# Two elementwise steps of the entmax starting bound, from VectorE to GpSimd

## The diff under test

For each quad the multiplication by 1/n and the subtraction from n ** -0.5 go to GpSimd; the scan (running mean) and the minimum stay on VectorE, each now behind a wait on GpSimd's semaphore, and GpSimd waits for VectorE's top_step before each of its two. Each of the four is an entry of its own, so the table can put others between them. The tables of all engines are written anew, VectorE's with four entries more a step (37 for 33).

```diff
@@ -1127,20 +1128,39 @@
         for j in range(2):
             dve.max(out=self.top[:, 2 * pair + j, :], in_=self.ps[:, self.bank("scores", s, pair), j * MEM:(j + 1) * MEM])\
                .then_inc(self.top_step, 1)
-        if pair % 2 == 0:
-            return
-        quad, heads = number // 2, slice(2 * pair - 2, 2 * pair + 2)
-        each = lambda a: a[:, :].unsqueeze(1).to_broadcast([P, 4, TOP])
+
+    def quad_of(self, s, quad):
+        return s * self.QUADS + quad, slice(4 * quad, 4 * quad + 4)
+
+    def each(self, a):
+        return a[:, :].unsqueeze(1).to_broadcast([P, 4, TOP])
+
+    def pool_shares(self, pool, s, quad):
+
+        number, heads = self.quad_of(s, quad)
+        pool.wait_ge(self.top_step, 5 * number + 4)
+        pool.tensor_tensor(self.top[:, heads, :], self.top[:, heads, :], self.each(self.g.top_share), ALU.mult).then_inc(self.shared, 1)
+
+    def dve_running(self, dve, s, quad):
+
+        number, heads = self.quad_of(s, quad)
         flat = lambda a: a.rearrange("p h n -> p (h n)")
-        dve.wait_ge(self.top_step, 7 * quad + 4)
-        dve.tensor_tensor(self.top[:, heads, :], self.top[:, heads, :], each(self.g.top_share), ALU.mult).then_inc(self.top_step, 1)
-        dve.wait_ge(self.top_step, 7 * quad + 5)
+        dve.wait_ge(self.shared, 2 * number + 1)
         dve.tensor_tensor_scan(flat(self.running[:, heads, :]), flat(self.g.top_decay[:, :, :]), flat(self.top[:, heads, :]),
                                0.0, ALU.mult, ALU.add)\
            .then_inc(self.top_step, 1)
-        dve.wait_ge(self.top_step, 7 * quad + 6)
-        dve.tensor_tensor(self.running[:, heads, :], each(self.g.top_roots), self.running[:, heads, :], ALU.subtract).then_inc(self.top_step, 1)
-        dve.wait_ge(self.top_step, 7 * quad + 7)
+
+    def pool_bounds(self, pool, s, quad):
+
+        number, heads = self.quad_of(s, quad)
+        pool.wait_ge(self.top_step, 5 * number + 5)
+        pool.tensor_tensor(self.running[:, heads, :], self.each(self.g.top_roots), self.running[:, heads, :], ALU.subtract)\
+            .then_inc(self.shared, 1)
+
+    def dve_least(self, dve, s, quad):
+
+        number, heads = self.quad_of(s, quad)
+        dve.wait_ge(self.shared, 2 * number + 2)
         dve.tensor_reduce(self.vec["start"][:, heads], self.running[:, heads, :], AX.X, ALU.min).then_inc(self.start_ready, 1)
 
     def act_start(self, act, s, pair):
@@ -1301,20 +1321,22 @@
 INTERLEAVED = {
...
     "dve":
...
-        "l*7 a1 r0*2 a1 x1 r0 x1 r0*7 l r0*2 x1 l x1*2 r0*3 x1 r0*2 x1*2 r0 l r0 x1 r0*5 l r0*2 l r0*6 l*2 r1*3 r0 r1*9 r0 r1 r0 r1*4 "
-        "r0 r1 r0 r1*3 r0 r1*2 r0 r1 r0*3 r1 r0*3 r1*4 r0 r1 r0 r1*2 r0*5 r1 r0*5 l r0*8 l r1*2 r0 r1*10 r0 r1 r0 r1*7 r0 r1 r0 r1 r0 "
-        "r1 r0 r1 r0*6 r1*4 r0 r1*4 r0*11 r1 r0*2 l r0*6 r1*2 r0 r1*13 x0*2 r1*2 x0 r1*15 x0*2 r1 x0 x1*3 x0 x1*4",
...
+        "r0*4 a1 x1 r0 x1 r0*10 l x1 r0 l x1 l r0 x1 r0 x1 r0*2 x1*2 r0*2 x1 r0*6 l r0*8 l*2 r1*2 r0 l r1*14 r0 r1 r0 r1 r0 r1 r0 r1*2 "
+        "r0 r1*3 r0 r1 r0 r1*2 r0 r1 r0*6 r1 r0 r1 r0 r1*2 r0 r1*2 r0 r1*2 r0*9 r1 r0 l r0*8 r1*6 r0 r1 l r1*9 r0 r1 r0 r1 r0 r1 r0 "
+        "r1*2 r0 r1 r0 r1*2 r0 r1 r0 r1 r0 r1 r0 r1 r0*5 r1 r0 r1*4 r0 r1*2 r0 r1 r0*3 r1 r0*7 l r0*8 r1*4 r0 r1*15 x0*2 r1*2 x0 r1*15 "
...
     "pool":
-        "p*5 m l*2 p l p l*12 x0 l*12 x0 l*5 x1 r0*3 l*2 x1 r0 l r0*2 l r1*4 r0*3 r1*2 r0*3 r1*4 r0*3 r1*2 r0*3 r1*3 x0 r1*3 x1",
+        "p*5 m l*2 p l p l*12 x0 l*12 x0 l*5 r0*2 x1 r0*5 l x1 r0 l*2 r0*2 r1*7 r0*2 r1 l r0*5 r1*2 r0*3 r1*7 r0*2 r1 r0*5 r1*2 r0*3 "
+        "r1*7 x0 r1*3 x1",
...
@@ -1413,8 +1435,13 @@
         yield "act", ("queries", *at, quad)
     for s in range(STEPS):
         for pair in range(pairs):
-            for engine in ("pe", "dve", "act"):
+            for engine in ("pe", "dve"):
                 yield engine, ("scores", *at, s, pair)
+            if pair % 2:
+                for engine, what in (("pool", "shares"), ("dve", "running"), ("pool", "bounds"), ("dve", "least")):
+                    yield engine, (what, *at, s, pair // 2)
+        for pair in range(pairs):
+            yield "act", ("scores", *at, s, pair)
         for k in range(EVALS + 1):
             on_dve = [pair for pair in range(pairs) if 2 * pair + 2 > ACT_HEADS[k]] if k else []
             for pair in on_dve:
```

More of the change, by code:

```diff
@@ L1023, in __init__ @@
         self.scores_full, self.top_step = sem("scores_full"), sem("top_step")
+        self.shared = sem("shared")
         self.start_ready, self.base_ready = sem("start_ready"), sem("base_ready")
@@ L1303 @@
     "pe":
-        "p*13 a0 p*2 a0*4 p a0*4 m p a0 m*2 a0 m a0 p*3 m*5 x0 a1 x0 a1*3 x0 a1*3 x0*3 a1*2 x0*3 a1*3 x0 a1 r0 a1*4 r0 a1 r0*2 a1*2 "
-        "r0*2 x1*10 r1*4 r0 r1 r0 r1 r0*8 r1*9 r0*2 r1 r0*8 r1*9 r0*2 r1 r0*4 x0*6 r1*6 x1*2 x0*3 x1*7",
+        "p*13 a0 p*2 a0*4 p a0*4 m p a0 m p*2 m p a0 m*2 a0 m*4 x0 a1 x0 a1*3 x0 a1*3 x0 a1*2 x0*4 a1 x0 a1*2 x0 a1 r0 a1*4 r0 a1 r0*2 "
+        "a1*2 r0*2 x1*10 r1*5 r0*2 r1 r0*8 r1*9 r0 r1 r0*9 r1*9 r0*2 r1 r0*4 x0*6 r1*6 x1*2 x0*3 x1*7",
     "act":
[4 rows of a table removed]
[4 rows of a table added]
     "dve":
[4 rows of a table removed]
[5 rows of a table added]
     "pool":
-        "p*5 m l*2 p l p l*12 x0 l*12 x0 l*5 x1 r0*3 l*2 x1 r0 l r0*2 l r1*4 r0*3 r1*2 r0*3 r1*4 r0*3 r1*2 r0*3 r1*3 x0 r1*3 x1",
+        "p*5 m l*2 p l p l*12 x0 l*12 x0 l*5 r0*2 x1 r0*5 l x1 r0 l*2 r0*2 r1*7 r0*2 r1 l r0*5 r1*2 r0*3 r1*7 r0*2 r1 r0*5 r1*2 r0*3 "
+        "r1*7 x0 r1*3 x1",
 }
@@ L1550, in _ @@
                     ends[n].pool_rstd(pool)
+                elif what == "shares":
+                    retrieval[n][at[0]].pool_shares(pool, *at[1:])
+                elif what == "bounds":
+                    retrieval[n][at[0]].pool_bounds(pool, *at[1:])
                 elif what == "numerator":
@@ L1655, in _ @@
                     retrieval[n][at[0]].dve_relus(dve, *at[1:])
+                elif what == "running":
+                    retrieval[n][at[0]].dve_running(dve, *at[1:])
+                elif what == "least":
+                    retrieval[n][at[0]].dve_least(dve, *at[1:])
                 elif what == "stats":
```

## The computation

```python
NUM_STEPS, NUM_HEADS, HEAD_DIM = 3, 8, 128            # memory of N = 256 rows
...
for _ in range(NUM_STEPS):
    scores = jnp.einsum('bhsd,hnd->bhsn', xi, K) * beta
    w = entmax15(scores)          # clip(x - tau, 0) ** 2, tau such that a row sums to 1
    xi = jnp.einsum('bhsn,hnd->bhsd', w, V)
```

## Where the time went without the edit

| | |
|---|---|
| time, median of 2 runs | 246.94 us |
| the profiled execution: its time, span of the slowest core | 246.49 us, 244.7 us |
| busy: PE, DVE, ACT, POOL | 192.8, 189.1, 168.9, 71.1 us (79, 77, 69, 29%) |
| chain that ended last: PE, DVE, ACT, POOL | 40, 23, 21, 7% of the span |
| retrieval of both tiles, from the first MAX8 to the last bound | 96.5 to 201.5 us |

### Its profile

How to read it: one execution, slowest core, us unless ns; L and a number is a source line. 1 busy time by engine, 2 the same in 40 slices (tenths; PEclk the granted TensorE clock), 3 DMA queues, 4 the chain that set the end, 5 groups by cost and what they waited for, 6 DMA issues and landing times.

```text
span 244.7 us, 4196 instructions; the slowest of 8 cores (242.2 to 244.7 us)
## 1 busy us (share of the span) xinstructions
PE 192.8 (79%) x1436; PEld 161.3 (66%) x1436; DVE 189.1 (77%) x523; ACT 168.9 (69%) x336; POOL 71.1 (29%) x163
## 2 busy tenths in 40 slices
PE   7878888997999899895899402989204999499995
PEld 7767666865678578694879102979103998479783
DVE  1689697899899688898989899998998787760211
ACT  2138575789999756575888779978689898576010
POOL 3526942084574525124131002021112001210100
PEclk9999997999999999999799755899855799989999
DMA  5999992000000000000000000000000000000000
GB/s 106 297 288 359 319 335 121 0 1 3 3 0 3 1 3 0 0 3 0 1 1 3 0 0 0 0 0 3 1 1 1 0 3 0 0 1 3 0 21 21
DMA packets 3477, 11.65 MB, mean 48 GB/s; under 512 B 384, under 2 KB 1024, under 8 KB 2688
## 3 DMA queue, kind: packets, MB, share of 16 engines
q1 hardware_dynamic: 3456, 11.39, 14.8%
HBM read 11.12 MB, written 0.26 MB: 47 GB/s over the span
## 4 chain that ended last, share of the span: by engine, by line
PE 40%; DVE 23%; ACT 21%; POOL 7%; issue 4%; DMA 3%; SPq 1%; POOLq 0%; DVEq 0%; ACTq 0%
ACT r_over L1161 14%; PE banks L887 9%; PE banks L734 6%; DVE r_stats L1180 6%; PE banks L910 5%; PE banks L1288 3%; PE banks L1101 3%; DMA X<-in_x_own 3%; PE banks L704 3%; PE banks L1119 3%; DVE r_top L1128 2%; ACT r_scores L1294 2%; ACT r_scores L1151 2%; PE banks L1087 2%; POOL lut_leaf L619 2%
## 5 line engine op out<-in xcount | busy, mean ns | idle before, releaser
L1161 ACT ACTIVATE r_over<-r_scores,r_nt 128x256 f32<-128x256 f32 x132 | 54.5, 498 | 6.9 <-POOL r_nt L1228 3.2
L619 POOL TENSOR_SCALAR lut_leaf<-lut_bit,lut_delta,constants 128x536 f32<-128x536 int32 x28 | 33.0, 1188 | 32.4 <-DVE lut_leaf L639 31.6
L1288 PE MATMUL banks<-ident,r_over 128*128 128x128 f32 x96 | 16.1, 324 | 24.3 <-ACT r_over L1161 24.2
L1180 DVE BATCH_NORM_STATS2 r_stats<-r_over 128x6 f32<-128x512 f32 x48 | 31.1, 688 | 3.1 <-ACT r_over L1161 2.6
L1288 PEld LDWEIGHTS banks<-ident,r_over 128*128 128x128 f32 x96 | 13.4, 167 | 27.8 <-issue 27.0
L1119 PE MATMUL banks<-r_K,r_xi 128*128 128x256 f32 x96 | 24.5, 396 | 5.6 <-ACT r_scores L1151 5.6
L1151 ACT ACTIVATE r_scores<-banks,r_start 128x256 f32<-128x256 f32 x48 | 19.1, 484 | 6.7 <-DVE r_start L1144 6.7
L1101 PE MATMUL banks<-r_scores,r_V 128*128 128x128 f32 x192 | 23.7, 282 | 0.0
L639 DVE COPY_PREDICATED lut_leaf<-lut_bit,lut_leaf 128x536 f32<-128x536 int32 x32 | 23.7, 794 | 0.0
L1119 PEld LDWEIGHTS banks<-r_K,r_xi 128*128 128x128 f32 x96 | 17.7, 195 | 8.8 <-issue 6.7
L1101 PEld LDWEIGHTS banks<-r_scores,r_V 128*128 128x128 f32 x192 | 23.1, 199 | 0.4 <-ACT r_scores L1294 0.4
(11 more groups left out here) (158 smaller groups left out, 380.0 us busy)
## 6 DMA issues: line engine op xcount, KB each, us to landing
idx<-in_idx SPq DMA_DIRECT2D x1, 1340.0 KB, 22.2
x_ctx<-in_x_ctx SPq DMA_DIRECT2D x4, 256.0 KB, 6.3
w_gate<-in_w_gate SPq DMA_DIRECT2D x1, 1024.0 KB, 14.4
w_up<-in_w_up SPq DMA_DIRECT2D x1, 1024.0 KB, 16.1
w_down<-in_w_down SPq DMA_DIRECT2D x1, 1024.0 KB, 19.0
r_wq<-in_Wq SPq DMA_DIRECT2D x1, 1024.0 KB, 23.2
r_wo<-in_Wo SPq DMA_DIRECT2D x1, 1024.0 KB, 26.6
idx<-in_idx SPq DMA_DIRECT2D x1, 536.0 KB, 12.7
```

The costliest lines, as they stand in the source:

```text
L619: pool.tensor_scalar(self.leaf_of(n, k), self.bit[0][:, :], self.delta[:, k:k + 1], pairs[:, k, 0:1], ALU.mult, ALU.add)\
L1161: act.activation(self.over[:, h, :], self.S[:, h, :], ACT.Relu, bias=self.vec["nt"][:, h:h + 1]).then_inc(self.act_relu, 1)
L1180: dve.bn_stats(self.stats[k % 2][:, h:h + 2, :].rearrange("p a b -> p (a b)"), over[:, h:h + 2, :].rearrange("p a b -> p b a")).then_inc(s ...
L1288: last = pe.transpose(self.ps[:, self.bank(*use), (h % 2 * MC + c) * P:(h % 2 * MC + c + 1) * P], self.over[:, h, c * P:(c + 1) * P], self ...
```

## Forecast, written ahead of the run

VectorE was taken as nearly always busy in the retrieval, with 23% of the chain of waits, alternating with ScalarE and TensorE. Terms -1.5 + 2.0, part off the chain, made about +0.3 us: 247.2 us, range 244.4 to 249.8.

## Timing with the edit

Faster: a run takes 1.0% less time than it did.

The changed kernel takes 244.11 us (median of 11 runs, 243.46 to 245.47), against 246.83 us (10 runs) for the kernel before: a ratio of 0.9896, 95% interval 0.9874 to 0.9919. It is faster by 1.0%, and the time lies just under the predicted range.

The account below looks back on a forecast made before the run.

Parts of the forecast that it names:

- Where VectorE finds other work in its place: In the retrieval of both tiles: only there is taking the two operations, 4.6 us of busy time, off VectorE worth something.
- Four quads, r0's second and third step, give back up to 1.5 us: Only these quads have r1 work between the bound's four steps on VectorE; they give back up to 1.5 us.
- The other eight quads add 2.0 us: In r0's first step and all of r1, VectorE waits out GpSimd: nothing freed, 8 x 0.25 = 2.0 us added.
- The rewritten tables may shift either way by 1 to 2 us: The newly written instruction tables may make the kernel faster or slower by 1 to 2 us.
- ScalarE would wait longer for the bound: ScalarE's three waits for the bound, 6.7 us in all, each grow by the same 0.25 us.
- The strongest way to a slower kernel: GpSimd operations take 0.5 us, not 0.2, twice in each of eight quads: 4.8 us on the chain, so 252 us.

## Looking back

### Why the prediction was wrong

The main cause of the gain is the new order of VectorE's instructions in the two stretches where r0's second and third step meet r1's second solve, together with the division of the bound that lets the solve's small steps stand between its parts. With the new tables and all four operations on VectorE the kernel took 244.85 us, 0.9941 of before; with the two operations on GpSimd in the old order 247.03 us, 1.0027; with everything changed 244.11 us, 0.9896. And with only r1's solve put back to its old place in the changed kernel it took 245.14 us, 0.9959: 0.63% of the 1.04% gone. Each ratio is to the kernel before as measured beside it: 246.43 us beside the first two, 246.83 us beside the full change and 246.53 us beside the last. The move to GpSimd adds to the new order the rest, 0.45% of the time by the two ratios, whose intervals just touch. That it adds something is shown on one chip: the mean span of the eight cores is 242.0 us with none of the work on GpSimd and 241.3 us with r0's four quads of the second and third step there (standard errors 0.08 and 0.06).

- "Where VectorE finds other work in its place" the move is worth something: right, and it was the right condition. In the old order, where it finds none, it gained nothing.
- Four quads, r0's second and third step, give back up to 1.5 us: right in place, too large in size. With only these four on GpSimd the kernel took 244.13 us, with none 244.85, both on one chip: 0.7 us by the medians, and 0.7 us by the mean span of the cores as well. By the traces it is one quad that counts, the first of r0's third step: counted from its last MAX8 pair its bound came 0.43 us sooner, and TensorE, next in the chain, resumed 0.45 us sooner. The rest may lie with the cores whose TensorE clock fell in the longer wait (last section); that was not separated. With only the other eight on GpSimd it took 245.10 us, no better than none.
- The other eight quads add 2.0 us: this step of the sum failed. The waits are there, at about the size forecast: where nothing stands between its parts, a quad takes VectorE 0.22 us longer (0.96 us for 0.74). But in r1's steps ScalarE is mostly still busy with relus and squares of the other tile when the bound comes, so the waits end nothing. In the old order 12 x 0.22 = 2.6 us more on VectorE cost the kernel 0.6 us, and the eight quads in the new order cost 0.25 us by the medians, inside the uncertainty, and nothing by the mean span of the cores (242.0 us with and without). The sum gave these 2.0 us nearly full weight, though VectorE held only 23% of the chain of waits.
- "The rewritten tables may shift either way by 1 to 2 us": this term, left at zero, was the largest. It measured -1.5 us (0.59% of 246.8). It could be read before the run. In the old order VectorE stood idle 0.64 us for TensorE's scores while r1's solve was ready to go on behind it, and ScalarE then idled 0.69 us for that solve's threshold. The new table puts two steps of the solve ahead of that wait. In r0's third step it is the other way round: four steps of the solve, which stood ahead of r0's last MAX8 pair, go behind it, and ScalarE, which there waits for r0's bound, waits 2.49 us instead of 3.12. I had counted which r1 entries stand between the parts of the bound, as places where VectorE is kept busy, and had not asked which of them ScalarE waits for next.
- ScalarE would wait longer for the bound, by 0.25 us three times: right once, in r0's first step, where the parts stand back to back (1.34 us for 1.12). In the second and third step it waits less, 2.05 for 2.38 and 2.49 for 3.12 us, as the new order brings the bound sooner. With two small new waits the sum is 6.4 for 6.6 us.
- The strongest way to a slower kernel, GpSimd at 0.5 us an operation: did not come. The operations took 0.252 us; one of the 24 took 0.727.

The Trainium skill, "PSUM — Partial Sum Buffer", section "Engine vs sequencer instructions", says that the queues of ScalarE, VectorE and GpSimd are "strict FIFO". The traces of VectorE agree: r1's ready steps, 0.17 us each, stayed behind a MAX8 that waited 0.64 us for TensorE, until the table was changed.

What is not settled: the new solve order put into the old kernel, with the bound undivided, gained nothing (246.3 us, 1.0007). Its trace shows that either r0's bound or r1's threshold then comes late (ScalarE idles 0.39 us in the first stretch and 0.66 us in the second). That the division into four entries is what serves both was argued from that trace; no kernel with the new tables and an undivided bound was run. The 0.63% that putting the solve back cost is also not the price of the order alone: VectorE's waits for GpSimd, 0.37 and 0.36 us in a quad, then have nothing to fill them. What makes the 0.41% that is left with the solve put back was not taken apart. Nor was the effect of the new tables outside these two stretches measured by itself; in the traces it nearly cancels.

### What to carry to other kernels

When two chains share an engine that runs in order, list what the next engine needs from each and when, and put the few small steps on which it waits ahead of any instruction that itself waits; dividing a block of dependent small operations is worth it for the places it opens, even on the same engine. Work moved to an idle engine frees its old engine only where the queue has something else to run during the round trip; here a quad with nothing in between took VectorE 0.22 us longer, and one with statistics of the other tile in between 0.43 us less. Even then it counts only where the next engine is waiting for it. When a change comes with a rewritten schedule, price the schedule by what each engine waits for, not as noise around zero.

### What was unexpected in the hardware

The round trip to GpSimd is cheap: VectorE idles 0.36 to 0.37 us around an operation of 0.25 us, which leaves 0.06 us for each of the two crossings. The same operation takes 0.19 us on VectorE itself and 0.26 us with the gaps around it, so the round trip costs 0.11 us more.

A shorter wait of TensorE was worth more than its length on the cores whose clock fell. Ahead of r0's last scores of the third step TensorE waited 2.86 us before, 2.81 us with the new tables alone, and 2.36 us once GpSimd had taken r0's two operations. On some cores the granted clock fell from 1.00 to 0.50 (2.4 to 1.2 GHz) in that wait or just behind it, and four matmuls took 1.9 to 2.05 us instead of 1.10. In the one profiled execution of each kernel that was so on five of eight cores before, on two with the new tables alone, on three with only the other eight quads moved, on none with the full change (one core 1.80, one 1.49 us). Before, the slow matmuls cost nothing, since VectorE was behind anyway (104.8 to 105.0 us of retrieval on all cores); with the solve moved and the bound undivided they did cost, 105.7 to 105.9 us on the cores concerned against 104.1 to 104.8. The Trainium skill, "TensorE: Matmul & The Clock Gate", section "What's actually happening", calls the throttled state the default and says that activity releases the throttle. The traces agree in that the clock fell in, or right behind, a stretch in which TensorE did nothing. Since the time is that of the slowest core, one core that falls there can set it.
